# Last group's shared path in two halves of its tokens, the gates of the last two groups apart, one mix on GpSimd, and the gate steps of the loop placed anew

**Trace summary.** One profiled execution on the slowest core, in us unless ns is written; L12 is line 12 of the kernel. 1 busy time (PEld: TensorE's weight loads), 2 busy tenths in 40 slices (PEclk: granted clock), 3 DMA queues, 4 the chain that ended last, 5 costly groups with the idle time before them and its releaser, 6 DMA issues. The chain is left out here.

```text
span 824.6 us, 14028 instructions
## 1 busy us (share of the span) xinstructions
PE 810.2 (98%) x4114; PEld 689.3 (84%) x4114; DVE 582.0 (71%) x1203; ACT 442.0 (54%) x790; POOL 16.8 (2%) x47
## 2 busy tenths in 40 slices
PE   9999999999999999999999999999999999999995
PEld 7888888888888888888888888888899999898984
DVE  6887777777877787778777777787733444465655
ACT  6665555555555555555555555555654334443433
POOL 1200000000000000000000000010011000000000
PEclk9999999999999999999999999999999999999997
DMA  8001001001001001000000200000401145464531
GB/s 306 2 1 39 0 1 40 1 0 41 0 0 38 1 0 39 2 1 27 12 0 1 66 0 0 1 0 0 153 14 35 29 153 174 146 202 155 180 116 51
DMA packets 15472, 41.81 MB, mean 51 GB/s; under 512 B 2658, under 2 KB 7858, under 8 KB 15282
## 3 DMA queue, kind: packets, MB, share of 16 engines
q1 hardware_dynamic: 15266, 40.91, 14.8%
q10 hardware_dynamic: 144, 0.26, 0.1%
HBM read 39.07 MB, written 2.10 MB: 50 GB/s over the span
## 5 line engine op out<-in xcount | busy, mean ns | idle before, releaser
L338 ACT ACTIVATE act<-psG 128x512 f32<-128x512 f32 x288 | 172.3, 598 | 244.5 <-PE psG L793 243.4
L528 DVE TENSOR_TENSOR hid<-act,psU 128x512 f32<-128x512 f32 x288 | 197.8, 687 | 123.4 <-ACT act L338 115.0
L481 DVE TENSOR_TENSOR rbuf<-hid,rbuf 128x512 fp32r<-128x512 f32 x288 | 197.3, 685 | 0.0
L344 ACT ACTIVATE rbuf<-hid 128x512 fp32r<-128x512 f32 x288 | 179.5, 623 | 2.3 <-DVE hid L528 1.8
L791 PE MATMUL psY<-rbuf 128*128 128x512 f32 x288 | 112.0, 389 | 0.0
L792 PE MATMUL psY<-rbuf 128*128 128x512 f32 x288 | 112.0, 389 | 0.0
L793 PE MATMUL psY<-rbuf 128*128 128x512 f32 x288 | 112.0, 389 | 0.0
L791 PE MATMUL psG<-xhi,rbuf 128*128 128x512 f32 x287 | 112.0, 390 | 0.0
L793 PE MATMUL psG<-xlo,rbuf 128*128 128x512 f32 x287 | 111.9, 390 | 0.0
L792 PE MATMUL psG<-xhi,rbuf 128*128 128x512 f32 x287 | 111.9, 390 | 0.0
L791 PE MATMUL psU<-xhi,rbuf 128*128 128x512 f32 x287 | 111.8, 390 | 0.0
(11 more groups left out here) (133 smaller groups left out, 901.6 us busy)
## 6 DMA issues: line engine op xcount, KB each, us to landing
raw<-in_w SPq DMA_DIRECT2D x16, 768.0 KB, 4.4
ebuf<-in_w SPq DMA_DIRECT2D x16, 768.0 KB, 4.5
raw<-in_wsets SPq DMA_DIRECT2D x9, 768.0 KB, 4.4
wcat<-in_W SPq DMA_DIRECT2D x32, 64.0 KB, 1.8
xT<-in_xt SPq DMA_DIRECT2D x7, 256.0 KB, 5.2
out_x<-h SPq DMA_DIRECT2D x6, 256.0 KB, 5.4
exT<-in_ex_t SPq DMA_DIRECT2D x1, 1024.0 KB, 9.5
raw<-in_wsets SPq DMA_DIRECT2D x2, 256.0 KB, 4.0
```

What stands on the lines that cost most here:

```text
L338: sc.activation(act[:, c % 2, :], psG[c % 2][:, :], ACT.Silu).then_inc(silu_done, 1)
L344: sc.activation(ring((s - 1) // FC % 2, k, 0), hid[:, k, :], ACT.Copy).then_inc(hi_done, 1)
L481: ve.tensor_tensor(dst, value, hi.bitcast(F32), ALU.subtract).then_inc(done, 1)
L528: ve.tensor_tensor(hid[:, c, :], act[:, c % 2, :], psU[c % 2][:, :], ALU.mult).then_inc(mul_done, 1)
```

**Starting point.**

| what | value |
|---|---|
| median of 3 runs | 825.1 us (825.09 to 826.56) |
| the profiled execution | 826.43 us, span 824.6 us |
| TensorE busy | 810.2 us (98%) |
| VectorE busy | 582.0 us (71%) |
| ScalarE busy | 442.0 us (54%) |
| GpSimd busy | 16.8 us (2%) |

**Computes.**

```python
def ffn(x, wi0, wi1, wo):
    return gelu_tanh(x @ wi0) * (x @ wi1) @ wo
share_out  = ffn(x, sWi0, sWi1, sWo)                  # one shared set of weights, 128 -> 512 -> 128
expert_out = ffn(x, Wi0[t], Wi1[t], Wo[t])            # t = the sequence's type, one of 5
gate_in = concat([expert_out[:, 0], share_out[:, 0]]) # first token of each sequence
w = softmax(relu(gate_in @ g0) @ g1)                  # two numbers per sequence
x = x + expert_out * w[0] + share_out * w[1]
```

**Modification.** In the loop the gate steps of a pair move: columns from step 6 to 3 of the next pair's first group, hidden from 6 to 4, relu from 7 to 4, logits from step 0 of the second group to 5 of the first, max from there to 6, tanh and weights to 7, the first mix from step 2 to 1. The last group has a slot of its own: its shared path runs over 64 tokens of each sequence (256 columns) at a time, four half chunks at the odd steps and four at steps 8 to 11. The gate of the second-to-last group and that of the last group run apart, on 4 columns each; the second-to-last group is mixed by GpSimd and stored whole, the last group is mixed straight from PSUM and stored in two parts.

```diff
 # SyncE
-            for i in range(4):
+            sp.wait_ge(o6_done, 1)
+            sp.dma_start(out[:, B - 2 * GB:B - GB, :], osb[:, 0, :, :]).then_inc(out_sem[0], 16)
+            for i in range(2):
                 sp.wait_ge(o_done, 2 * GB * (NPAIR - 1) + i + 1)
...
 # GpSimd
+            pool.wait_ge(gate_dve, GATE_STEPS * NPAIR)
+            pool.wait_ge(o_done, 2 * GB * (NPAIR - 1))
+            for j in range(GB):
+                pool.tensor_scalar(z[:, 0, j, :], ssb[:, LAST_RING, j, :], gw[:, 1, j:j + 1], None, ALU.mult) \
+                    .then_inc(z6_done, 1)
+                pool.tensor_scalar(last_e[:, 0, j, :], esb[:, LAST_RING, j, :], gw[:, 0, j:j + 1], None, ALU.mult) \
+                    .then_inc(z6_done, 1)
...
+            pool.tensor_tensor(z[:, 0, :, :], z[:, 0, :, :], xT[:, b:b + GT].rearrange("p (j n) -> p j n", j=GB), ALU.add) \
+                .then_inc(z6_done, 1)
...
+            pool.tensor_tensor(osb[:, 0, :, :], z[:, 0, :, :], last_e[:, 0, :, :], ALU.add).then_inc(o6_done, 1)
 # ScalarE
-                    if k == 1 and mix is not None:
-                        gate_tanh(mix)
+                    if k == 7 and mix is not None:
+                        gate_tanh(mix)
+            def half_hi(k, h, c):
+                sc.wait_ge(mul3, 8 * LAST + k + 1)
...
+                sc.activation(shid(c, 0)[:, h * HW:(h + 1) * HW], hid[:, k % 4, 0:HW], ACT.Copy).then_inc(shi, 1)
+            def last_group():
+                for k in range(12):
+                    gelu(8 * LAST + k, GT if k < 8 and k % 2 == 0 else HW)
...
+                    if k == 6:
+                        gate_tanh(NPAIR - 1, 0, GB)
+                    if k == 10:
+                        gate_tanh(NPAIR, GB, 2 * GB)
+                    if k == 7:
+                        half_hi(k, 0, 3)
+                    if k >= 8:
+                        half_hi(k, 1, k - 8)
-            shared_out(NG - 1)
-            gate_tanh(NPAIR - 1)
+            sc.wait_ge(gate_dve, GATE_STEPS * (NPAIR + 1))
+            for j in range(GB):
+                sc.activation(last_e[:, 1, j, :], psY[1][:, j * P:(j + 1) * P], ACT.Identity,
+                              scale=gw[:, 0, GB + j:GB + j + 1]).then_inc(last_scaled, 1)
 # VectorE
             def mix(p, half, k):
+                if (half, k) == (0, 3):
+                    gate_columns(p)
+                if (half, k) == (0, 4):
+                    gate_relu(p)
                 if (half, k) == (0, 6):
-                    gate_columns(p)
+                    gate_max(p)
                 if (half, k) == (0, 7):
-                    gate_relu(p)
-                if (half, k) == (1, 0):
-                    gate_max(p)
-                if (half, k) == (1, 2):
                     gate_weights(p)
+                if (half, k) == (1, 1):
                     mix_shared(p, 0)
+            def last_group():
+                p, q = NPAIR - 2, NPAIR - 1
+                for k in range(12):
...
+                    ve.tensor_tensor(hid[:, k % 4, 0:width], act[:, k % 2, 0:width], psU[k % 2][:, 0:width], ALU.mult) \
+                        .then_inc(mul3, 1)
+                    if k == 0:
+                        shared_lo(LAST - 1, FC - 1)
+                        mix_shared(p, 0)
+                    if k == 1:
+                        mix_shared(p, 1)
+                    if k in (2, 4, 6):
+                        half_lo(k - 1, 0, k // 2 - 1)
+                    if k == 2:
+                        group_columns(LAST - 1)
+                        mix_expert(p, 0)
+                    if k == 3:
+                        gate_relu(q, 0, GB)
+                    if k == 4:
+                        mix_expert(p, 1)
+                    if k == 5:
+                        gate_max(q, 0, GB)
+                    if k == 6:
+                        gate_weights(q, 0, GB)
+                    if k == 7:
+                        half_lo(k, 0, 3)
+                        last_columns()
+                    if k == 8:
+                        gate_relu(NPAIR, GB, 2 * GB)
+                    if k == 10:
+                        gate_ratio(NPAIR, GB, 2 * GB)
+                    if k == 11:
+                        gate_exp(NPAIR, GB, 2 * GB)
+                    if k >= 8:
+                        half_lo(k, 1, k - 8)
+                    if k == 9:
+                        gate_max(NPAIR, GB, 2 * GB)
+                gate_norm(NPAIR, GB, 2 * GB)
...
+            for j in range(GB):
+                ve.scalar_tensor_tensor(out=part[:, 1, j, :].rearrange("p (h n) -> p h n", h=2), in0=both[:, :, j, :],
+                                        scalar=gw[:, 1, GB + j:GB + j + 1],
...
+                if j % 2 == 1:
...
+                    ve.tensor_tensor(osb[:, 1, j - 1:j + 1, :], part[:, 1, j - 1:j + 1, :], last_e[:, 1, j - 1:j + 1, :],
+                                     ALU.add).then_inc(o_done, 1)
 # TensorE
             def mix(p, half, k):
-                if (half, k) == (0, 6):
+                if (half, k) == (0, 4):
                     gate_hidden(p)
-                if (half, k) == (1, 0):
+                if (half, k) == (0, 5):
                     gate_logits(p)
+            def half_in(k, h):          # gate and up: six fp32r matmuls of 256 columns
...
+            def half_down(h, c):        # three of 256 columns, after half_lo of the chunk
...
+            def last_group():
+                for k in range(8):
+                    if k % 2 == 0:
+                        expert_in(LAST, k // 2)
+                        expert_down(*((LAST, k // 2 - 1) if k else (LAST - 1, GB - 1)))
+                    else:
+                        half_in(k, 0)
+                        if k == 1:
+                            shared_down(LAST - 1, FC - 1)
+                        else:
+                            half_down(0, k // 2 - 1)
+                    if k == 3:
+                        gate_hidden(NPAIR - 1, 0, GB)
+                    if k == 4:
+                        gate_logits(NPAIR - 1, 0, GB)
+                expert_down(LAST, GB - 1)
+                half_down(0, FC - 1)
+                half_in(8, 1)
+                gate_hidden(NPAIR, GB, 2 * GB)
+                half_in(9, 1)
+                half_down(1, 0)
+                gate_logits(NPAIR, GB, 2 * GB)
+                half_in(10, 1)
+                half_down(1, 1)
+                half_in(11, 1)
+                half_down(1, 2)
+                half_down(1, 3)
```

More of the change, by code:

```diff
@@ L50 @@
 RBUF = RING_AT + 2 * FC * 2 * GT
-LAST_RING = (NPAIR - 1) % 2 * 2
+LAST = NG - 1
+LAST_RING = LAST % 4 - 1
+HALF = P // 2
+HW = GB * HALF
 GATE_STEPS = 12
@@ L144, in shid, with by_half @@
             return (xlo if lo else xhi)[:, c * GT:(c + 1) * GT]
+        def by_half(ap, h):
+            return ap.rearrange("p (j n) -> p j n", j=GB)[:, :, h * HALF:(h + 1) * HALF]
         def eb(j):
@@ L184, in build_kernel @@
         z_done, o_done = sem("z_done"), sem("o_done")
+        z6_done, o6_done = sem("z6_done"), sem("o6_done")
         TL0 = ROUNDS * TILES
@@ L276, in _ @@
             finish_pair(NPAIR - 2)
-            for i in range(4):
+            sp.wait_ge(o6_done, 1)
+            sp.dma_start(out[:, B - 2 * GB:B - GB, :], osb[:, 0, :, :]).then_inc(out_sem[0], 16)
+            for i in range(2):
                 sp.wait_ge(o_done, 2 * GB * (NPAIR - 1) + i + 1)
-                b0 = B - 2 * GB + 2 * i
-                sp.dma_start(out[:, b0:b0 + 2, :], osb[:, i // 2, i % 2 * 2:i % 2 * 2 + 2, :]) \
-                    .then_inc(out_sem[i // 2], 16)
+                b0 = B - GB + 2 * i
+                sp.dma_start(out[:, b0:b0 + 2, :], osb[:, 1, 2 * i:2 * i + 2, :]).then_inc(out_sem[1], 16)
             for half in range(2):
-                sp.wait_ge(out_sem[half], 16 * (NPAIR + 1))
+                sp.wait_ge(out_sem[half], 16 * (NPAIR + half))
         @block.gpsimd
@@ L315, in _ @@
                     expert_columns(bass.ds(8 * p + s, 1), s // GB, s % GB, 8 * p + (s - 7))
+            pool.wait_ge(gate_dve, GATE_STEPS * NPAIR)
[5 more added lines that the diff above has]
+                    .then_inc(z6_done, 1)
+            b = (LAST - 1) * GT
+            pool.wait_ge(z6_done, 2 * GB)
+            pool.tensor_tensor(z[:, 0, :, :], z[:, 0, :, :], xT[:, b:b + GT].rearrange("p (j n) -> p j n", j=GB), ALU.add) \
+                .then_inc(z6_done, 1)
+            pool.wait_ge(out_sem[0], 16 * (NPAIR - 1))
+            pool.wait_ge(z6_done, 2 * GB + 1)
+            pool.tensor_tensor(osb[:, 0, :, :], z[:, 0, :, :], last_e[:, 0, :, :], ALU.add).then_inc(o6_done, 1)
         @block.scalar
@@ L436, in expert_out, with gate_tanh, gelu, l3_slot @@
                               psY[1][:, :], ACT.Copy).then_inc(e_out, 1)
-            def l3_slot(g, half, first=False, last=False, mix=None):
+            def gate_tanh(q, n0=0, n1=2 * GB):
+                sc.wait_ge(gate_dve, GATE_STEPS * q + 6)
```

(187 more changed lines are left out.)

**Outcome.** Run time stayed within half a per cent, down by 0.46%.

| | before | after |
|---|---|---|
| median | 825.4 us (825.09 to 826.56, 5 runs) | 821.75 us (821.37 to 822.21, 5 runs) |
| profiled execution, span | 826.43 us, 824.6 us | 821.37 us, 819.4 us |
| TensorE / VectorE / ScalarE / GpSimd busy | 810.2 / 582.0 / 442.0 / 16.8 us | 809.4 / 584.3 / 440.5 / 23.8 us |

The ratio after to before is 0.9954, 95% interval 0.9943 to 0.9965: 3.65 us faster by the medians. The engines' work is nearly the same; GpSimd does 7 us more.

What follows compares the result with a forecast made beforehand. Where the change acts, TensorE was taken to run without a gap but for one gate wait per pair, with a serial tail behind it; -2.1 - 6.7 + 3.5 + 0.6 = -4.7 gave 820.4 us, range 818.0 to 822.8.

Steps and rivals of the forecast that it cites:

- the tail: Serial stretch after the shared path's last split: 11.9 us cut to about 5.2 (-6.7), against +3.5 and +0.6 ahead of it.
- the gate steps of the loop: Three TensorE waits for the gate's columns, 0.7 us each, vanish once copies run over a chunk ahead: -2.1 us.
- What remains behind the last split: End of kernel: three half matmuls and hand-over 0.5, mix of four blocks 2.1, store 2.4; 11.9 to 5.2 us, -6.7.
- the term for how much later the last split comes: Last group: four half chunks in one chain at the end make the last split some 3.5 us later, +3.5.
- a crowded VectorE in the last group's first half: VectorE nearly full in the last group's first half, where odd chunks are half as long: +0.6 us.
- the chain of the half chunks itself: Last group's end: gelu, product, high part, next gelu beside low part; about 1.45 us a chunk, 5.8 for four.
- The way to slower: Last group: half chunks wholly serial, 2.5 us each (+4.2), crowded VectorE another 1.5: 826.1 us; chance of slower 0.04.

**Why the prediction came out right, and what in it was mis-sized.**

The forecast was 820.4 us, the change measured 821.75 against 825.4 before. Direction and range were right; the point was 1.35 us too fast, because of errors that partly cancel, and that they do is luck: the loop gave 0.7 us more than forecast, the tail 1.9 less.

**The main cause, the gate steps of the loop, was named and undersized.** The forecast took the idle time of the three waits of TensorE for the gate's columns, 3 x 0.70 = 2.1 us. From one pair's first matmul to the next the time fell from 40.04 to 39.10 us, 0.94 a pair, so it was 2.8. The moved steps alone, on the kernel before, gave 822.67 us against 825.28 (ratio 0.9970, interval 0.9961 to 0.9979), about 2.6 of the 3.65 us. With the loop's two pairs put back to the old places in the changed kernel it took 823.88 us, and those two pairs were 1.9 us longer than in the changed kernel. So most of the measured gain is these three waits. The sum took the wait's row for its price; the matmuls on both sides lose their overlap too, about 0.24 us each time.

**What remains behind the last split was right.** (The last split is the last low part of the shared path; only its down matmuls, the mix and the store come after it.) Forecast: from 11.9 us to 5.2, since the gate of the last group runs beside its second token half and GpSimd mixes the group before. Measured: 5.2.

**The step that failed is the term for how much later the last split comes.** The forecast had 3.5 us for the four half chunks that now come at the end and 0.6 for a crowded VectorE in the last group's first half, 4.1 in all. Measured from the last group's first matmul the last split ended at 27.1 us instead of 21.4; with 0.4 us of another pair's logits no longer in that stretch it is 6.1. So 2.0 of the 2.6 us that the forecast gave the tail were lost there, and the tail as a whole gave only about 0.7.

One part of the miss is GpSimd, 1.6 us. The forecast counted its mix as work off the path that costs nothing. Its two additions of 128x512, 1.28 and 1.30 us, run while VectorE works through the second half of the tokens, and VectorE's operations with two SBUF inputs stood still for them: a low part (value minus high part) took 1.36 us instead of 0.42, the gate's maximum over 4 columns 1.07 instead of 0.16. With the two additions left out both were back at 0.42 and 0.16, the tail was 1.6 us shorter, and the kernel took 820.59 us. The last split then ended 25.5 us after the group's first matmul, which is 4.5 later than before, against the 4.1 forecast. With copies in their place, 0.61 us each, the two rows grew by 0.26 and 0.22 us and the kernel took 820.43. So the hold is not a matter of two-input operations on GpSimd; a copy holds VectorE too, only for a shorter time.

The Trainium skill says the same in its page "SBUF — State Buffer", section "Who interferes with whom": a VectorE instruction with two SBUF inputs contends with a GpSimd instruction that reads SBUF. By the same section of the Trainium skill the ports that the two share are an exclusive lock, and the order of issue decides which of them waits. The traces agree: both of VectorE's operations started after GpSimd's, and took 0.94 us more for the low part and 0.91 for the maximum. That section of the Trainium skill also says that a VectorE instruction with at most one SBUF input does not contend, outside the modes that use two ports. The trace agrees: the gate's copy of its logits out of PSUM, at 810.24, took 0.15 us while the second addition ran.

The other part is the chain of the half chunks itself. The forecast priced each at 1.45 us, 5.8 for four. From the end of the first half's last split to the end of the last one they took 8.9 us, and still 7.4 with GpSimd's additions left out. There the splits ended 2.87, 1.23, 2.03 and 1.24 us apart: the first and the third half chunk are the dear ones. In the program's order TensorE's matmuls for them stand behind down matmuls that wait for an earlier split (0.80 and 0.40 us of waiting in that trace), so gelu, product, high and low part start only after it. No run moved these matmuls, so this cause is read from the order and the rows and not shown by an experiment. The last group's first half paid 1.2 us back: its last split came 18.2 us after the group's first matmul, 2.9 less than the whole group's took before without those logits, where the forecast's numbers come to 1.7 (5.8 - 3.5 - 0.6). So 1.6 for GpSimd and 1.6 for the chain, less 1.2, are the 2.0 that were lost.

In sum, from the traces: -2.8 in the loop, -6.8 behind the last split, +6.1 ahead of it, -3.5 us.

**The way to slower came in part.** It priced each half chunk at 2.5 us, run in series, and 1.5 more for the crowded VectorE in the first half. The half chunks came nearer to that than to the forecast: 2.2 us each on average, and 1.8 with GpSimd's additions left out, when every second one ran in series (2.87 and 2.03) and the others overlapped (1.23 and 1.24). It did not make the kernel slower because the first half was 1.2 us shorter than forecast instead of longer, the loop gave 0.7 more, and the part behind the last split came out as forecast.

**What to carry to other kernels.**

Price a wait of a saturated TensorE by the start-to-start period of the stretch, not by its idle row. Additions and copies handed to an idle GpSimd are free only where VectorE has no operation with two SBUF inputs in that stretch: look at what VectorE runs at that time, and keep long ones out of a tail in which VectorE is on the path. When a chain of chunks is priced, go through each engine's program order: by the rows here, a chunk whose first matmuls stand behind a wait for an earlier chunk runs in series with it. When a tail is cut by overlapping halves, take the part behind the last dependency and the part ahead of it as separate terms, as the second is the one that hides surprises.

**What the runs showed of the hardware.**

GpSimd's scaling of 128x128 by a column of numbers starts every 0.58 us and shows rows of 0.60, while its copy of four times as many columns takes 0.61. For all that length it held VectorE by hardly anything: a low part of 256 columns took 0.48 beside it (at 807.66) and 0.43 (at 804.85) instead of 0.42. So the row of such a scaling is not the time it holds VectorE, while an addition or a copy of 128x512 held it up to its end.

TensorE's granted clock differed in two tails that run the same code. Granted clock, changed kernel first, then the one with the loop's gate steps put back, over the stretch with the last three matmuls (the columns behind the engines' busy times are clock, DMA share, GB/s):

```profile
813.70:815.90 2.20, 0.62 (x3) 0.41 (x3) 1.66 (x7) 1.19 (x5) 0.00 (x0) 1.00 0.00 0
```

```profile
815.80:818.00 2.20, 1.01 (x3) 0.71 (x3) 1.36 (x6) 1.20 (x5) 0.00 (x0) 0.61 0.00 0
```

The same three matmuls of 256 columns, after waits of 1.3 and 0.6 us in both kernels, kept 2.4 GHz in one and fell towards 1.2 GHz in the other: 0.62 against 1.01 us busy, and the whole tail 0.4 us longer. In the kernel before, with the gate in series, 815.40 to 824.6 had a granted clock of 0.50. What tipped it here was not tried.

The first 4 us of 512-column matmuls differ between executions. Before:

```profile
5.96 0.63 PE L818 MATMUL psG<-xhi,rbuf 128*128 128x512 f32 x1
6.38 0.63 PE L820 MATMUL psG<-xlo,rbuf 128*128 128x512 f32 x1
```

After:

```profile
6.07 0.39 PE L938 MATMUL psU<-xhi,rbuf 128*128 128x512 f32 x1
6.30 0.39 PE L940 MATMUL psU<-xhi,rbuf 128*128 128x512 f32 x1
```

Matmuls of 512 columns start 0.43 us apart until about 9.4 us in the one profile and 0.23 apart in the other, with a granted clock of 1.00 recorded in both. That accounts for the 1.7 us between the profiles ahead of the change. The code of this part is the same in both; with the loop's gate steps moved and nothing else, matmuls there started 0.23 us apart too (6.10 to 6.33), and the profile of the kernel before is the only one of six with 0.43. Why is left open.
